# Swin-like window attention after a 31x31 convolution: the turned row maxima kept in spare columns of the scores' bank, and another order of instructions

## The diff under test

The turned maxima leave the ring: they go to columns 296 and up of the first bank of `ps_s`, and the ring has eleven uses in place of twelve. The first score product of a step therefore also waits until the maxima of the strip before have been read.

```diff
     with ExitStack() as ctx:
         def sb(name, shape, dtype=F32):
             return ctx.enter_context(nc.sbuf_tensor("b_" + name, shape, dtype))
...
 
-        USES = [("w1a", MLPS, "gelu_done", 3, 1), ("w1b", MLPS, "gelu_done", 3, 2), ("w1c", MLPS, "gelu_done", 3, 3),
-                ("ot", PROJ, "ot_done", 1, 1), ("var1", QKV, "lg1", 1, 1), ("wo", PROJ, "t1_done", 1, 1),
-                ("q", QKV, "q_done", 1, 1), ("k", QKV, "k_done", 1, 1), ("var2", PROJ, "lg2", 1, 1),
-                ("w2", MLPS, "y_done", 1, 1), ("mt", ATT, "mx_rest", 1, 1), ("v", QKV, "v_done", 1, 1)]
+        USES = [("w1a", MLPS, "gelu_done", 3, 1), ("w1b", MLPS, "gelu_done", 3, 2),
+                ("w1c", MLPS, "gelu_done", 3, 3), ("ot", PROJ, "ot_done", 1, 1),
+                ("var1", QKV, "lg1", 1, 1), ("wo", PROJ, "t1_done", 1, 1),
+                ("q", QKV, "q_done", 1, 1), ("k", QKV, "k_done", 1, 1),
+                ("var2", PROJ, "lg2", 1, 1), ("v", QKV, "v_done", 1, 1),
+                ("w2", MLPS, "y_done", 1, 1)]
         NU = len(USES)
 
...
                     return
                 if p == 0:
                     pe.wait_ge(stk_loaded[m % 2], LOADS * (m // 2 + 1))
+                    after(pe, i, "mx_rest", m)
                 after(pe, i, "mx_done", PAIRS * m + p)
                 products(ps_s, q_st, k_st, m, p, SLOT).then_inc(S["s_ps"], 1)
 
@@ -1047,9 +1062,8 @@
                 if m is None:
                     return
                 pe.wait_ge(S["mx_done"], PAIRS * (m + 1))
-                wait_bank(pe, i, s, "mt")
                 rows_q = WS + TOK
-                pe.transpose(bank(i, s, "mt")[0:NMAX, 0:rows_q], mx[0:rows_q, :], cc("ident")[0:rows_q, 0:rows_q]).then_inc(
+                pe.transpose(ps_s[0:NMAX, 0, MAXAT:MAXAT + rows_q], mx[0:rows_q, :], cc("ident")[0:rows_q, 0:rows_q]).then_inc(
                     S["mt_ps"], 1)
```

```diff
+                scores(i, att, 0)
+                below_max(i, soft, 1)
+                times_v(i, proj, 1)
                 expand(i, s, mlps, 0, "w1a")
-                below_max(i, soft, 1)
-                scores(i, att, 0)
-                times_v(i, proj, 1)
                 expand(i, s, mlps, 1, "w1b")
-                below_max(i, soft, 2)
+                scores(i, att, 1)
                 expand(i, s, mlps, 2, "w1c")
...
-                scores(i, att, 1)
+                below_max(i, soft, 2)
+                scores(i, att, 2)
...
-                scores(i, att, 2)
+                scores(i, att, 3)
...
-                    for j, name in enumerate("qk"):
-                        product(i, s, name, wqk[:, j, :], h1[:, :], C, name + "_ps")
+                    product(i, s, "q", wqk[:, 0, :], h1[:, :], C, "q_ps")
+                if qkv is not None:
+                    pe.wait_ge(S["h1_done"], qkv + 1)
+                    product(i, s, "k", wqk[:, 1, :], h1[:, :], C, "k_ps")
                 below_max(i, soft, 3)
-                scores(i, att, 3)
+                max_rows(i, s, att)
                 if proj is not None:
                     spread(i, s, proj, "var2", sq2_hi, sq2_lo, "sq2_split", "var2")
+                if qkv is not None:
+                    wait_bank(pe, i, s, "v")
+                    for p in range(PAIRS):
+                        for w in range(2):
+                            t = slice((2 * p + w) * TOK, (2 * p + w + 1) * TOK)
+                            ins = pe.matmul(bank(i, s, "v")[WS * w:WS * w + TOK, p * C:(p + 1) * C], h1[0:C, t],
+                                            wv[:, :], start=True, stop=True, skip_group_check=True)
+                    ins.then_inc(S["v_ps"], 1)
                 if mlps is not None:
...
-                max_rows(i, s, att)
-                if qkv is not None:
-                    wait_bank(pe, i, s, "v")
...
-                    ins.then_inc(S["v_ps"], 1)
             steps(pe, step)
```

```diff
-                if qkv is not None:
-                    dve.wait_ge(S["sq1_high"], qkv + 1)
-                    dve.tensor_tensor(sq1_lo[:, :], sq1[:, :], sq1_hi[:, :].bitcast(F32), ALU.subtract).then_inc(
-                        S["sq1_split"], 1)
+                row_max(i, att, 1)
...
-                row_max(i, att, 1)
+                row_max(i, att, 2)
...
-                row_max(i, att, 2)
+                row_max(i, att, 3)
...
-                row_max(i, att, 3)
-                if proj is not None:
-                    dve.wait_ge(S["rstd2"], proj + 1)
-                    after(dve, i, "h2_split", proj)
-                    dve.tensor_tensor(h2[:, :], ps_xc[0:C, 0:NT], rstd[:, :], ALU.mult).then_inc(S["h2_done"], 1)
-                if mlps is not None:
-                    dve.wait_ge(S["w2_ps"], mlps + 1)
-                    after(dve, i, "added", mlps - 1)
-                    dve.scalar_tensor_tensor(y[:, mlps % 2, :], bank(i, s, "w2")[0:C, 0:NT], cols[0:C, B2:B2 + 1],
-                                             t1[:, mlps % 2, :], ALU.add, ALU.add).then_inc(S["y_done"], 1)
-                if proj is not None:
-                    high(i, proj, h2_hi, h2, "h2_done", "w1_ps", NM, "h2_high")
-                    dve.wait_ge(S["h2_high"], proj + 1)
-                    dve.tensor_tensor(h2_lo[:, :], h2[:, :], h2_hi[:, :].bitcast(F32), ALU.subtract).then_inc(
-                        S["h2_split"], 1)
                 if att is not None:
-                    maxima = bank(i, s, "mt")[0:NMAX, 0:2 * WS].rearrange("r (w t) -> r w t", w=2)[:, :, 0:TOK]
+                    maxima = ps_s[0:NMAX, 0, MAXAT:MAXAT + 2 * WS].rearrange("r (w t) -> r w t", w=2)[:, :, 0:TOK]
...
+                if proj is not None:
+                    dve.wait_ge(S["rstd2"], proj + 1)
+                    after(dve, i, "h2_split", proj)
+                    dve.tensor_tensor(h2[:, :], ps_xc[0:C, 0:NT], rstd[:, :], ALU.mult).then_inc(S["h2_done"], 1)
+                if proj is not None:
+                    high(i, proj, h2_hi, h2, "h2_done", "w1_ps", NM, "h2_high")
...
+                if mlps is not None:
+                    dve.wait_ge(S["w2_ps"], mlps + 1)
+                    after(dve, i, "added", mlps - 1)
+                    dve.scalar_tensor_tensor(y[:, mlps % 2, :], bank(i, s, "w2")[0:C, 0:NT], cols[0:C, B2:B2 + 1],
+                                             t1[:, mlps % 2, :], ALU.add, ALU.add).then_inc(S["y_done"], 1)
+                if proj is not None:
+                    dve.wait_ge(S["h2_high"], proj + 1)
+                    dve.tensor_tensor(h2_lo[:, :], h2[:, :], h2_hi[:, :].bitcast(F32), ALU.subtract).then_inc(
+                        S["h2_split"], 1)
                 if att is not None:
-                    dve.wait_ge(S["mx_mid"], att + 1)
-                    dve.tensor_tensor(mx_planes[:, 2, :, :], mx_rest[:, :, :], mx_planes[:, 1, :, :],
-                                      ALU.subtract).then_inc(S["mx_split"], 1)
+                    dve.wait_ge(S["mx_rest"], att + 1)
+                    dve.tensor_copy(mx_planes[:, 1, :, :], mx_rest[:, :, :]).then_inc(S["mx_mid"], 1)
```

```diff
             pool.wait_ge(S["par_loaded"], 16 * NPAR)
 
-            def mid_terms(n, m, i):
+            def mid_high(n, m, i):
                 if n is None:
                     return
                 pool.wait_ge(S["gelu_done"], NM * n + m + 1)
                 after(pool, i, "w2_ps", n)
                 pool.tensor_scalar(mid_hi[:, m, :], mid[:, m, :], 1.0, 0.0, ALU.mult, ALU.add).then_inc(
                     S["mid_high"], 1)
+
+            def mid_low(n, m):
+                if n is None:
...
-                mid_terms(mlps, 0, i)
+                if qkv is not None:
+                    pool.wait_ge(S["sq1_high"], qkv + 1)
+                    pool.tensor_tensor(sq1_lo[:, :], sq1[:, :], sq1_hi[:, :].bitcast(F32), ALU.subtract).then_inc(
+                        S["sq1_split"], 1)
+                mid_high(mlps, 0, i)
...
-                mid_terms(mlps, 1, i)
+                mid_low(mlps, 0)
...
-                mid_terms(mlps, 2, i)
                 if gn is not None:
...
                         S["t0_high"], 1)
+                if gn is not None:
+                    pool.wait_ge(S["t0_high"], gn + 1)
+                    pool.tensor_tensor(t0_lo[:, gn % 2, :], t0[:, gn % B, :], t0_hi[:, gn % 2, :].bitcast(F32),
+                                       ALU.subtract).then_inc(S["t0_split"], 1)
+                mid_high(mlps, 1, i)
+                mid_low(mlps, 1)
+                mid_high(mlps, 2, i)
                 if proj is not None:
                     pool.wait_ge(S["sq2_high"], proj + 1)
-                    after(pool, i, "var2", proj)
                     pool.tensor_tensor(sq2_lo[:, :], sq2[:, :], sq2_hi[:, :].bitcast(F32), ALU.subtract).then_inc(
                         S["sq2_split"], 1)
...
+                mid_low(mlps, 2)
+                if qkv is not None:
...
-                if gn is not None:
-                    pool.wait_ge(S["t0_high"], gn + 1)
```

(33 more changed lines are left out.)

## The program it belongs to

```python
x = x + conv31x31_depthwise(group_norm(x)) + bias
...
t = windows(roll(group_norm(x), -3))                 # (2048 windows, 49, 96)
h = layer_norm(t)
q, k, v = heads(h @ wq + bq), heads(h @ wk + bk), heads(h @ wv + bv)
attn = softmax(q @ k.T / sqrt(8))                    # per window and head
t = t + (attn @ v) @ wo + bo
h = layer_norm(t)
t = t + gelu(h @ w1 + b1) @ w2 + b2                  # 96 -> 384 -> 96
x = x + roll(unwindows(t), 3)
```

## Baseline

| | before |
|---|---|
| time, median of 2 runs | 6720.91 us (6706.97 to 6734.85) |
| profiled execution: time | 6737.65 us |
| its span | 6735.8 us |
| its mean granted TensorE clock | 0.857 of full |
| busy over the span: TensorE matmuls | 6217.8 us (92%) |
| VectorE, ScalarE, GpSimd | 3617.2, 3447.6, 3531.2 us (54, 51, 52%) |
| shares of the chain that ended last: TensorE, VectorE, ScalarE, GpSimd | 53, 8, 5, 4% |
| low part of the square of PROJ on GpSimd (L746), mean | 1010 ns |
| the same for QKV on VectorE (L918), between 3000 and 4000 us, median | 553 ns (50 or 51 steps) |

### Its profile

How to read it: one execution, slowest core, us unless ns; L and a number is a source line. 1 busy time by engine, 2 the same in 40 slices (tenths; PEclk the granted TensorE clock), 3 DMA queues, 4 the chain that set the end, 5 groups by cost and what they waited for, 6 DMA issues and landing times.

```text
span 6735.8 us, 234176 instructions
## 1 busy us (share of the span) xinstructions
PE 6217.8 (92%) x100144; PEld 4891.4 (73%) x100144; DVE 3617.2 (54%) x6330; ACT 3447.6 (51%) x4952; POOL 3531.2 (52%) x4566
## 2 busy tenths in 40 slices
PE   6999999998799999999999999999999999999998
PEld 6999999998466666666666666666666666666665
DVE  2222222222466666565566666667666666656663
ACT  3344343443455555455555555556555555555554
POOL 2222222222466666565566666566666666656564
PEclk9999999999687788797788887779878888878796
DMA  4344443442555555454455555555555555545552
GB/s 114 98 114 107 102 114 102 106 111 58 109 121 112 111 116 115 104 121 105 103 120 111 115 114 110 109 111 124 122 110 122 118 120 123 122 105 122 108 123 46
DMA packets 1099837, 740.87 MB, mean 110 GB/s; under 512 B 465428, under 2 KB 1070708, under 8 KB 1098708
## 3 DMA queue, kind: packets, MB, share of 16 engines
q1 hardware_dynamic: 1069620, 687.18, 46.4%
q0 software_dynamic: 29184, 38.71, 2.4%
HBM read 409.02 MB, written 316.46 MB: 108 GB/s over the span
## 4 chain that ended last, share of the span: by engine, by line
PE 53%; DVE 8%; issue 5%; ACT 5%; POOL 4%; DVEq 0%; ACTq 0%; POOLq 0%
PE ps_pv L1078 13%; PE ps_ring L1006 7%; PE ps_ring L1015 5%; PE ps_xc L1118 4%; PE ps_s L1032 3%; PE ps_ring L1133 3%; PE ps_ring L1023 3%; PE ps_t L1032 3%; DVE b_h_hi L899 3%; PE ps_ring L1017 2%; PE ps_ring L1016 2%; POOL b_sq_lo L746 2%; PE ps_ring L1104 2%; DVE b_y L956 2%; PE ps_ring L1024 2%
## 5 line engine op out<-in xcount | busy, mean ns | idle before, releaser
L1078 PEld LDWEIGHTS ps_pv<-b_vd,b_probs_t 128*64 128x64 f32 x24576 | 940.7, 164 | 213.7 <-issue 203.9
L802 ACT ACTIVATE b_probs_t<-ps_t 128x588 f32<-128x588 f32 x1024 | 665.7, 650 | 771.5 <-PE ps_t L1032 771.5
L1078 PE MATMUL ps_pv<-b_vd,b_probs_t 128*64 128x18 f32 x24576 | 994.0, 231 | 0.0
L892 DVE TENSOR_REDUCE b_mx<-ps_s 113x12 f32<-113x588 f32 x1024 | 783.1, 765 | 268.5 <-PE ps_s L1032 251.3
L223 POOL TENSOR_SCALAR xn<-xin,aff 96x896 f32<-96x896 f32 x192 | 233.3, 1215 | 1208.2 <-DVE aff L330 1195.5
L417 PE MATMUL ps_conv<-toep_hi,blocks_hi 128*128 128x304 f32 (+5 forms) x4032 | 844.1, 291 | 0.0
L417 PE MATMUL ps_conv<-toep_hi,blocks_lo 128*128 128x304 f32 (+5 forms) x4032 | 839.1, 290 | 0.0
L417 PE MATMUL ps_conv<-toep_lo,blocks_hi 128*128 128x304 f32 (+5 forms) x4032 | 838.0, 289 | 0.0
L715 POOL TENSOR_TENSOR b_mid_lo<-b_mid,b_mid_hi 128x392 fp32r<-128x392 f32 x768 | 797.3, 1038 | 64.1
L712 POOL TENSOR_SCALAR b_mid_hi<-b_mid 128x392 fp32r<-128x392 f32 x768 | 464.0, 604 | 637.8 <-ACT b_mid L815 632.6
L353 DVE SCALAR_TENSOR_TENSOR x1t<-ps_conv,biasb,xin 128x896 f32<-128x896 f32 x96 | 110.5, 1151 | 1024.4 <-PE ps_conv L417 1024.4
(11 more groups left out here) (145 smaller groups left out, 12663.1 us busy)
## 6 DMA issues: line engine op xcount, KB each, us to landing
stacked_qk<-b_planes SPq DMA_DIRECT2D x512, 220.5 KB, 3.1
b_q_st<-stacked_qk SPq DMA_DIRECT2D x512, 220.5 KB, 4.4
b_k_st<-stacked_qk SPq DMA_DIRECT2D x512, 220.5 KB, 5.6
toep<-filters_padded SPq DMA_DIRECT2D x96, 936.5 KB, 7.0
stacked_qk<-b_planes SPq DMA_DIRECT2D x512, 147.0 KB, 2.6
stacked_qk<-b_planes SPq DMA_DIRECT2D x512, 73.5 KB, 1.8
b_xs<-x_scratch SPq DMA_DIRECT2D x224, 147.0 KB, 3.2
out<-b_outs SPq DMA_DIRECT2D x224, 147.0 KB, 3.8
```

The source lines that it names most:

```text
L802: act.activation(pt[:, p, 0:HEADS * TOK].rearrange("k (e n) -> k e n", e=2), ps_t[:, :, 0:HPAIR * TOK], ACT.Exp, scale=float(DH) ** -0.5). ...
L892: dve.tensor_reduce(mx[0:rows_q, :].rearrange("q (e m p) -> q e m p", e=2, p=PAIRS)[:, :, :, p], ps_s[0:rows_q, :, 0:HPAIR * TOK].rearrang ...
L1078: ins = pe.matmul(to, pt[:, p, at:at + WS], vd[:, m % VR, p, h, :, :], start=True, stop=True, skip_group_check=True)
```

## Expected

The prediction took TensorE to bound the window pass. Winning 250 of 400 us of holes and 460 of 870 us lost to the lower clock gave 6721 - 710 = 6010 us, between 5700 and 6400 us.

## Timing with the edit

The edit saved 11.3% of the run time.

| | before | after |
|---|---|---|
| time, median | 6738.83 us (10 runs, measured beside the changed kernel) | 5969.17 us (11 runs, 5949.18 to 5984.44) |
| ratio to the kernel before | 1 | 0.887 (95% interval 0.8846 to 0.8894) |
| span of the profiled execution | 6735.8 us | 5953.3 us |
| mean granted clock over the span | 0.857 | 0.977 |
| VectorE, ScalarE, GpSimd busy | 3617.2, 3447.6, 3531.2 us | 3676.1, 3453.1, 3799.4 us |

What follows compares the result with a forecast made beforehand.

Steps and rivals of the forecast that it cites:

- about 400 us of holes: In the window pass of 4985 us, TensorE's idle time, the named holes being ends of chains.
- 870 us lost to the lower level: In the window pass, TensorE's matmuls busy 4583.5 us would take some 3710 us at the full level.
- 250 us of the holes: Part of TensorE's 400 us of idle time in the window pass that the change was to win.
- 460 us of the clock: Part of the 870 us lost to TensorE's lower clock, to be won because fewer holes keep the clock up.
- The term for the clock: In the window pass, fewer holes on TensorE should keep its clock up and win 460 of 870 us.
- The product for v and the first expansion stop waiting.: On TensorE, waits for y and for the maxima's ring place go; about 2.7 us of work stands before the expansion.
- The second spread keeps a wait.: On TensorE, it still waits: the turn of the maxima covers only part of square, high and low part.
- GpSimd has room in a step of 19.5 us but little in one of 15.: GpSimd, 3098 us busy before, gains about 1.0 us a step less small moves.
- The other side: GpSimd's strict order delays TensorE at both low parts, 256 us over 256 steps, about 6980 us; slower by over 2%: 0.08.

## Afterwards

### Why the prediction was right

The main cause of the 11.3% is the granted clock of TensorE. In the window pass the same matmuls are busy for 3943 us in place of 4584, at a clock of 0.98 in place of 0.81; that is 640 of the 782 us by which the profiled execution became shorter. The clock stays up because the changed order leaves TensorE fewer holes: while the clock was at the full level, TensorE idled 57 us in 1000 (between 3000 and 4000 us), where before it idled 118, in three holes close together (0.55, 0.73 and 0.45 us within 6 us ahead of one fall). Two runs show that the clock hangs on the holes: the kernel before, in its own order, with 14 useless products a step where TensorE used to wait, took 6252 us at a clock of 0.99, 7.3% less than before; and the changed kernel with one group of matmuls moved back to where it waits 2 us for VectorE took 7262 us at a clock of 0.72, 8% more than before. A third shows what holes are worth without the clock: with the new place of the maxima alone TensorE idled 265 us in the window pass, nearly the 260 of the changed kernel and 136 less than before, but the clock stayed at 0.81 and the kernel took 6579 us, only 2% less than before.

- *TensorE bounds the pass, with about 400 us of holes and 870 us lost to the lower level.* Right in kind, and both were where the gain came from; the 870 us were too many, as the next point shows.
- *250 us of the holes and 460 us of the clock are won, 6010 us.* Mis-sized, in opposite directions that nearly cancelled: 142 and 640 us. The time was 5969 us, so that it came so close to 6010 is partly luck. The term for the clock took it to recover by half; in the changed kernel it stays at the full level nearly always, 0.98 over the whole pass. That the gain still was 640 and not some 800 us is at least in part because clock times busy time counts each busy microsecond at the half level as half lost, and less is lost: in the kernel with the matmuls moved back the same 48 small ones took 1.58 us at the full level and 2.76 us at the half one, 1.75 times as long and not twice. By the same product the work of the changed kernel is 3864 us (0.98 of 3943), where the prediction had 3710.
- *The product for v and the first expansion stop waiting.* Right; neither is left among TensorE's waits, and the first expansion starts at 3015.39 us, when the low part it needs has been ready for 0.1 us. The prediction gave one of the two to the ring. The new place of the maxima alone does end both waits, but the expansion then waits up to 0.9 us for VectorE's low part of `h2`, and the kernel took 6579 us. The new order with the maxima back in the ring ends all three, and took 5974 us.
- *The second spread keeps a wait.* Right, and it grew, from 13.0 to 35.6 us in 1000 us. At about 0.6 us in nearly every step it did not bring the clock down for long: it fell twice in 1000 us.
- *GpSimd has room in a step of 19.5 us but little in one of 15.* Right. It is busy for 3361 us of the 4203 us pass, and the chain of waits that ended last runs through most of its list, round and round, at 16.10 us a step. That its list alone sets the step is not so: with the maxima back in the ring GpSimd had 5% of that chain in place of 35%, TensorE 30% and VectorE 19%, and the kernel took the same time. When the added low part was taken off GpSimd again, the wait for GpSimd shrank to 7.2 us in 1000 us, but VectorE then held up the scores by up to 1.0 us, the clock fell to 0.83 and the kernel took 6540 us. So at that place in VectorE's order there was no room for it; no other place was tried.
- *The other side, about 6980 us, if GpSimd's order delays TensorE by another half microsecond at each of two places and the clock stays at 0.81.* It did not come: one wait grew, to about 0.6 us in nearly every step, the other did not appear, and the clock rose.

The Trainium skill ("TensorE: Matmul & The Clock Gate", "Part 1: The HAM clock gate") says that the clock of the array has two rates and is gated by how busy the engine has lately been. The traces agree: the windows show 0.50 or 1.00, and values between only where a window holds a change.

How much of the gain the order would bring at an unchanged clock was not measured by itself. The kernel before with the 14 useless products gives a bound, if these do nothing for it but keep the clock up: with them the order of before took 6252 us, so some 490 of the 770 us can be had from the clock without any new order, and the rest, about 280 us, needs the new order (which also does without the useless products).

### What to carry to other kernels

Read the granted clock before the waits: where a busy TensorE runs at half level for part of the time, a hole costs the slow stretch behind it as well as itself. Judge an order by TensorE's idle time in the stretches at the full level, by how long its holes are and by how near each other they lie, and not by the idle time of the whole trace: where the clock is low the holes vanish, so that between 3000 and 4000 us the changed kernel idled 55 us and the slowest (the one with a wait of 2 us put back) 58, but 57 and 127 us in 1000 at the full level. No single one of the three ranked all kernels here: in the kernel before, TensorE's waits for other engines were at a clock of 0.80 no longer than in the changed one at 0.98 (0.8 us at most over the same stretch), but there were more of them; the changed kernel with the low part of the first square put back on VectorE idled only 61 us in 1000 at the full level, with holes of up to 1.0 us, at 0.83. Moving independent products into a hole mends it, and where there are none, a few useless products show cheaply what the clock is worth. After such a mend look for the circle that now holds the step, and move work from one engine to another only if that opens no hole on TensorE.

### What the runs showed of the hardware that was not expected

What TensorE did before its clock fell could be seen from kernel to kernel, between 3000 and 4000 us. In the changed kernel, with a wait of about 0.6 us at one place in nearly every step and two of 0.2 us or less, it fell only twice (0.98 over the stretch); one of these falls, at about 3322 us, came with no hole of over 0.6 us in the step ahead of it. In the kernel before with 14 useless products a step it was 1.00, though four holes were left, the longest of 1.5 us. In the kernel before, with three waits of 0.4 to 0.7 us on average (51, 39 and 24 times in 51 steps), it was 0.80. With the low part of the first square back on VectorE, and waits of up to 1.0 us for the scores in nearly every step, it was 0.83; with the first expansion moved back, and waits of up to 2.0 us in about three steps of four, 0.72. So no length of a single hole parts the kernels, and which measure of the holes decides was not found. In the last of these kernels, after a fall at 3043 us, TensorE was busy without a break and still stayed at the half level until 3066 us, 23 us, where a whole step of the changed kernel takes 16.1 us: the windows of 2 us from 3044 to 3066 us of that kernel all show 2.00 us busy at 0.50. So a hole is paid for a second time by most of the work of the step behind it.

The half level did not double what small matmuls take. In that kernel 48 of 18 columns each took 1.58 us at the full level and 2.76 us at the half one, 1.75 times as long, so clock times busy time overstates what is lost.

Some of VectorE's small operations took longer beside a GpSimd instruction. In the changed kernel, from the timeline of the step that ends at 3016 us: the cast of `h2` begins at 3011.83 us under a GpSimd subtraction that runs until 3012.89 us, and takes 1.27 us; a cast of the same size (the first square's high part, at 3016.79 us) takes 0.34 us. The middle plane of the maxima, which the change moved to VectorE, takes 0.99 us there, under GpSimd's sum for the output; on GpSimd it had taken 0.27 us. The Trainium skill ("SBUF — State Buffer", "Who interferes with whom") says that a cast on VectorE can contend with GpSimd for a shared pair of ports that one of them holds for a whole instruction. These rows agree: the casts end 0.21 and 0.07 us behind the GpSimd instruction beside them.
